# First layer: inputs transposed a step ahead, boundary sums added on VectorE, weight pieces moved, earliest slots for the experts' tiles

## What was changed

In the first layer, TensorE's transposes of the next step's input move ahead of the transposes of the hidden rows and of the up product, and ScalarE's and VectorE's copies of them move along. The three boundary tiles' results are copied to a buffer of their own, and VectorE adds them to the tiles of x before the first main tile is finished; the identity products that brought them into the down products' sums go, and so does the clearing of the buffer. The gathers of x run one step further ahead. Three weight units fewer are split in the first layer (`AHEAD` 12 to 9); these three (`LEAD`) are split during the shared tiles, ScalarE's half between the shared tiles' copies and VectorE's half behind them. The other fifteen follow the expert tiles in the numbers of `BESIDE`. The first tile of expert e gets no slot before `OPENS[e]` = 0, 1, 2, 3, 4, 5, 7, 15; slots left between belong to the expert before.

```diff
-AHEAD = 4 * UNITS
+AHEAD = 3 * UNITS
 
 OWN = 4
+
+OPENS = [RT - min((E - e) * TT, (TOPK * T + (E - e) * (P - 1)) // P) for e in range(E)]
+
+LEAD = UNITS
+BESIDE = [1, 2, 2, 2, 2, 1, 2, 0, 1, 0, 1, 0, 1]
+BESIDE += [0] * (RT - len(BESIDE))
...
-        fixes = aux[:, :].rearrange("p (t d) -> p t d", t=TT)
+        fixes = aux[:, 0:NF * D].rearrange("p (t d) -> p t d", t=NF)
...
+        def beside(k):
+            n = k - FIRST
+            at = AHEAD + LEAD + sum(BESIDE[:n])
+            return range(at, at + BESIDE[n]) if n < RT else ()
...
-            pool.memset(aux[:, :], 0.0).then_inc(s_zero, 1)
...
-                if i + 6 < NS:
+                if i < 0:
                     gather_x(i + 6)
+                if -1 <= i and i + 7 < NS:
+                    gather_x(i + 7)
                 if OWN <= i + 1 < AHEAD:
                     low(i + 1)
...
+                if s == NF + 4:
+                    act.wait_ge(s_fix, NF)
                 act.activation(normed[:, s % 2, :], x_rows(s), ACT.Identity, bias=shift[:, i % 2, 1:2],
...
             for i in range(-2, NS):
+                if 0 <= i + 1 < NS:
+                    input_high1(i + 1)
                 if 0 <= i - 1 < NS:
                     hidden_high1(i - 1)
                 if main(i - 3):
                     norm2(i - 3)
                 if 0 <= i < NS:
                     silu1(i)
-                if 0 <= i + 1 < NS:
-                    input_high1(i + 1)
...
             input_high(3)
+            high(AHEAD)
             take_shared(1)
             silu2(3)
             hidden_high(2)
+            high(AHEAD + 1)
             take_shared(2)
             hidden_high(3)
+            high(AHEAD + 2)
             take_shared(3)
             input_high(FIRST)
             input_high(FIRST + 1)
-            high(AHEAD)
             for k in range(FIRST, NK + 2):
                 ffn(k)
-                if AHEAD + k - (FIRST - 1) < NU:
-                    high(AHEAD + k - (FIRST - 1))
+                for n in beside(k):
+                    high(n)
...
                 if s < NF:
-                    if s == 0:
-                        dve.wait_ge(s_zero, 1)
-                    else:
-                        dve.wait_ge(s_x2, s)
-                    into = fixes[:, bass.ds(fix_tile[s], 1), :].rearrange("p a d -> p (a d)")
-                    dve.tensor_tensor(into, down1(s), into, ALU.add).then_inc(s_x2, 1)
+                    dve.tensor_copy(fixes[:, s, :], down1(s)).then_inc(s_x2, 1)
...
+            def add_fixes():
+                for s in range(NF, NS):
+                    dve.wait_ge(s_xg[s], 16)
+                dve.wait_ge(s_n1, NF + 4)
+                for b in range(NF):
+                    dve.wait_ge(s_x2, b + 1)
+                    if b:
+                        dve.wait_ge(s_fix, b)
+                    into = xa[:, bass.ds(fix_tile[b], 1), :].rearrange("p a d -> p (a d)")
+                    dve.tensor_tensor(into, fixes[:, b, :], into, ALU.add).then_inc(s_fix, 1)
+                dve.wait_ge(s_fix, NF)
...
             for i in range(-3, NS):
+                if i - 2 == NF:
+                    add_fixes()
                 if 0 <= i - 2 < NS:
                     finish1(i - 2)
+                if 0 <= i + 1 < NS:
+                    input_low1(i + 1)
                 if 0 <= i - 1 < NS:
                     hidden_low1(i - 1)
...
-                if 0 <= i + 1 < NS:
-                    input_low1(i + 1)
                 add_eps(i)
...
-                link(dve.tensor_tensor_scan(base[:, 1:E], ones8[:, 1:E], ntl[:, 0:E - 1], 0.0, ALU.mult, ALU.add))
+                dve.wait_ge(s_const, 9 + E)
+                link(dve.tensor_tensor_scan(base[:, 1:E], ntl[:, 0:E - 1], opens[:, 1:E], 0.0, ALU.add, ALU.max))
...
             hidden_low(3)
+            for n in range(AHEAD, AHEAD + LEAD):
+                low(n)
             input_low(FIRST)
             input_low(FIRST + 1)
...
                 ffn(k)
-                if AHEAD + k - FIRST < NU:
-                    low(AHEAD + k - FIRST)
+                for n in beside(k):
+                    low(n)
...
-                if main(s):
-                    if s == NF:
-                        pe.wait_ge(s_x2, NF)
-                    pe.matmul(down1(s), ident[:, :], fixes[:, s - NF, :], start=True, stop=False)
-                attend(down1(s), hidT_hi, hidT_lo, s, s_D1, first=not main(s))
+                attend(down1(s), hidT_hi, hidT_lo, s, s_D1)
...
             for i in range(-1, NS):
+                if 0 <= i + 1 < NS:
+                    transpose_in1(i + 1)
                 if 0 <= i - 1 < NS:
                     transpose_hid1(i - 1)
                 if 0 <= i < NS:
                     if i == 0:
                         pe.wait_ge(s_ctxlo, CE)
                     attend_up(i)
-                if 0 <= i + 1 < NS:
-                    transpose_in1(i + 1)
```

More of the change, by code:

```diff
@@ L45 @@
 NU = (E + 1) * UNITS
-AHEAD = 4 * UNITS
+AHEAD = 3 * UNITS
 OWN = 4
+OPENS = [RT - min((E - e) * TT, (TOPK * T + (E - e) * (P - 1)) // P) for e in range(E)]
+LEAD = UNITS
+BESIDE = [1, 2, 2, 2, 2, 1, 2, 0, 1, 0, 1, 0, 1]
+BESIDE += [0] * (RT - len(BESIDE))
+assert AHEAD + LEAD + sum(BESIDE) == NU
+assert all(AHEAD + LEAD + sum(BESIDE[:OPENS[e]]) >= (e + 2) * UNITS for e in range(E))
 fp32 = mybir.dt.float32
@@ L111, in build @@
         ones = sb("ones", [P, P], bf16)
-        ones8 = sb("ones8", [P, E])
+        opens = sb("opens", [P, E])
         spare = sb("spare", [P, -(-RT // NY), NY])
@@ L151, in build @@
         base = sb("base", [P, E])
-        fend = sb("fend", [P, E])
         slot_e = sb("slot_e", [P, TT, E])
@@ L188, in build @@
         at_ += E * TT
-        cmpj = aux[:, at_:at_ + RT * E].rearrange("p (r e) -> p r e", r=RT)
+        cmpj = aux[:, at_:at_ + RT * (E - 1)].rearrange("p (r e) -> p r e", r=RT)
         ps = es.enter_context(nc.psum_tensor("ps", [P, 8, 512], fp32))
@@ L209, in build @@
         s_xg = [sem(f"x_gathered{s}") for s in range(NS)]
-        s_zero = sem("fixes_zeroed")
+        s_fix = sem("fixes_added")
         s_st1, s_mv1, s_st2, s_mv2 = sem("stats1"), sem("mv1"), sem("stats2"), sem("mv2")
@@ L352, in _ @@
             pool.memset(minus_half[:, :], -0.5).then_inc(s_const, 1)
-            pool.memset(ones8[:, :], 1.0).then_inc(s_const, 1)
             pool.memset(taken[:, TT, :], 0.0).then_inc(s_const, 1)
@@ L357, in _ @@
             pool.memset(base[:, 0:1], 0.0).then_inc(s_const, 1)
+            for e in range(E):
+                pool.memset(opens[:, e:e + 1], float(OPENS[e])).then_inc(s_const, 1)
             def gather_x(s):
@@ L612, in order_tokens @@
                 dve.wait_ge(s_rank1, 1)
-                dve.wait_ge(s_const, 10)
+                dve.wait_ge(s_const, 9)
                 count = ps_r[:, 0:(TT + 1) * NF].rearrange("p (t e) -> p t e", e=NF)
@@ L856, in tile_experts @@
             def tile_experts():
-                link(dve.tensor_tensor(fend[:, :], base[:, :], ntl[:, :], ALU.add))
-                link(dve.tensor_tensor(cmpj, fend[:, :].unsqueeze(1).to_broadcast([P, RT, E]),
-                                       iota[:, 0:RT].unsqueeze(2).to_broadcast([P, RT, E]), ALU.is_le))
+                link(dve.tensor_tensor(cmpj, base[:, 1:E].unsqueeze(1).to_broadcast([P, RT, E - 1]),
+                                       iota[:, 0:RT].unsqueeze(2).to_broadcast([P, RT, E - 1]), ALU.is_le))
                 link(dve.tensor_reduce(tef[:, :], cmpj, AX, ALU.add))
-                dve.tensor_scalar(te[:, :], tef[:, :], float(E - 1), 1.0, ALU.min, ALU.add).then_inc(s_te, 1)
-                link(dve.tensor_scalar(need[:, :], tef[:, :], float(E - 1), float(AHEAD // UNITS - 2), ALU.min, ALU.max))
+                dve.tensor_scalar(te[:, :], tef[:, :], 1.0, None, ALU.add).then_inc(s_te, 1)
+                link(dve.tensor_scalar(need[:, :], tef[:, :], float(AHEAD // UNITS - 2), None, ALU.max))
                 dve.tensor_scalar(needi[:, :], need[:, :], float(UNITS), OWN - float(UNITS * (AHEAD // UNITS - 2)), ALU.mult,
@@ L951, in _, with products @@
         def _(pe):
-            def products(out, terms, done, first=True):
+            def products(out, terms, done):
                 n = len(terms) * 3
@@ L956, in products @@
                     for a, b in ((ah, bh), (ah, bl), (al, bh)):
-                        last = pe.matmul(out, a, b, start=first and q == 0, stop=q == n - 1)
+                        last = pe.matmul(out, a, b, start=q == 0, stop=q == n - 1)
                         q += 1
@@ L970, in _, with attend @@
             experts1 = {}
-            def attend(out, hi, lo, s, done, first=True):
+            def attend(out, hi, lo, s, done):
                 if s < NF:
@@ L976, in attend @@
                     cols = bass.ds(experts1[s] * D, D)
-                products(out, [(both(hi, lo, s % 2, k), (ctx_hi[:, k, cols], ctx_lo[:, k, cols])) for k in range(KD)], done,
-                         first)
```

(2 more changed lines are left out.)

## The computation

```python
# x: (4, 256, 256), ids: (4, 256), ctx: (4, 256, 256); all float32
def layer1(h, ids):                    # 4 experts, each one 256x256 matrix, ctx[e], used for all three products
    expert = minimum(clip(ids, 0, 12499) // 3125, 3)      # one expert for a token
    for e in range(4):
        y = (silu(h @ ctx[e].T) * (h @ ctx[e].T)) @ ctx[e].T   # up and gate have the same matrix
        out = where(expert == e, y, out)
    return out

def layer2(h):                         # 8 experts of width 341, the best 2 of each token, and a shared expert
    shared = silu(h @ sw1.T) * (h @ sw3.T) @ sw2.T
    p, i = top_k(softmax(h @ wr.T), 2)
    return shared + sum over the 2 of (p / sum(p)) * (silu(h @ ew1[i].T) * (h @ ew3[i].T)) @ ew2[i].T

x = x + layer1(layernorm(x), ids)
x = x + layer2(layernorm(x))
```

## Where the time went without the edit

| | |
|---|---|
| time, median of 3 runs | 195.74 us (194.94 to 196.46) |
| the profiled execution's own time | 196.35 us |
| its span in the profile | 194.5 us |
| TensorE busy (matmul) | 156.3 us, 80% |
| VectorE busy | 117.2 us, 60% |
| GpSimd busy | 105.0 us, 54% |
| ScalarE busy | 92.5 us, 48% |
| mean granted TensorE clock | 0.95 |
| the chain that ended last | TensorE 61%, VectorE 12%, DMA 8%, GpSimd 5%, ScalarE 5%, issue 5% |

### Its profile

The page is one execution under the profiler, slowest core; times in us unless marked ns, Lnnn a source line. Parts: engine busy times, 40 slices in busy tenths (PEclk is TensorE's granted clock), DMA queues, the critical chain, the costliest instruction groups (busy, mean ns, idle before and its releaser), DMA issues.

```text
span 194.5 us, 3901 instructions
## 1 busy us (share of the span) xinstructions
PE 156.3 (80%) x1128; PEld 148.0 (76%) x1128; DVE 117.2 (60%) x328; ACT 92.5 (48%) x214; POOL 105.0 (54%) x148
## 2 busy tenths in 40 slices
PE   4406988579989977599999999999999999996200
PEld 4304977479978876489999999999999999995200
DVE  4856887946875789346656655665443343437830
ACT  3416766468864332356656666565443443422000
POOL 7378879975893017851664665656644123112760
PEclk9999999958999999999999999999999999999755
DMA  4933453363522700315565757661332211128520
GB/s 139 286 100 118 135 123 116 99 174 110 177 72 76 250 5 0 111 54 157 144 188 142 222 150 192 184 178 62 68 94 82 85 56 40 45 68 287 212 98 10
DMA packets 15313, 23.85 MB, mean 123 GB/s; under 512 B 2336, under 2 KB 10912, under 8 KB 15296
## 3 DMA queue, kind: packets, MB, share of 16 engines
q1 hardware_dynamic: 12176, 15.10, 26.5%
q0 software_dynamic: 3120, 8.52, 14.8%
HBM read 18.51 MB, written 5.11 MB: 121 GB/s over the span
## 4 chain that ended last, share of the span: by engine, by line
PE 61%; DVE 12%; DMA 8%; POOL 5%; ACT 5%; issue 5%; SPq 1%; POOLq 1%; DVEq 0%
PE ps L957 49%; PE ps L964 9%; DMA stage<-expert_rows_by_choice 3%; POOL out L443 3%; DMA rows<-in_x,src 2%; DVE stats L661 2%; DMA stage<-in_w 2%; DVE ve L702 2%; DMA expert_rows_by_choice<-h,dst 1%; ACT silu L479 1%; PE ps L1123 1%; DVE aux L838 1%; POOL w_lo L388 1%; PE ps L1010 1%; DVE inT_lo L716 1%
## 5 line engine op out<-in xcount | busy, mean ns | idle before, releaser
L957 PE MATMUL ps<-w_hi,inT_hi 128*128 (+2 forms) x146 | 50.8, 348 | 4.3 <-DVE inT_lo L716 3.0
L957 PE MATMUL ps<-w_hi,inT_lo 128*128 (+2 forms) x146 | 46.9, 321 | 0.0
L957 PE MATMUL ps<-w_lo,inT_hi 128*128 (+2 forms) x146 | 46.9, 321 | 0.0
L957 PE MATMUL ps<-w_hi,hidT_hi 128*128 (+1 forms) x115 | 37.4, 325 | 4.0 <-DVE hidT_lo L746 2.3
L417 POOL DMA_INDIRECT rows<-h_rows,src x23 | 22.2, 967 | 25.1 <-PE ps L964 22.8
L751 DVE TENSOR_TENSOR hid<-silu,ps 128x342 f32<-128x342 f32 x31 | 15.8, 510 | 30.9 <-ACT silu L508 30.9
L957 PEld LDWEIGHTS ps<-w_hi,inT_hi 128*128 128x128 f32 x146 | 28.5, 196 | 7.3 <-issue 4.4
L508 ACT ACTIVATE silu<-ps 128x342 f32<-128x342 f32 x31 | 14.2, 457 | 39.7 <-PE ps L957 37.4
L957 PE MATMUL ps<-w_hi,hidT_lo 128*128 (+1 forms) x115 | 32.9, 286 | 0.0
L957 PE MATMUL ps<-w_lo,hidT_hi 128*128 (+1 forms) x115 | 32.8, 286 | 0.0
L957 PEld LDWEIGHTS ps<-w_lo,inT_hi 128*128 128x128 f32 x146 | 28.8, 197 | 0.0
(11 more groups left out here) (153 smaller groups left out, 274.4 us busy)
## 6 DMA issues: line engine op xcount, KB each, us to landing
stage<-in_w SPq DMA_DIRECT2D x18, 342.0 KB, 3.4
stage<-in_w SPq DMA_DIRECT2D x9, 384.0 KB, 4.2
xa<-in_ctx SPq DMA_DIRECT2D x4, 256.0 KB, 3.8
h_rows<-h SPq DMA_DIRECT2D x8, 128.0 KB, 2.8
rows<-h_rows SPq DMA_DIRECT2D x8, 128.0 KB, 2.2
aux<-expert_rows_by_choice SPq DMA_DIRECT2D x4, 256.0 KB, 6.0
stage<-expert_rows_by_choice SPq DMA_DIRECT2D x4, 256.0 KB, 6.2
rows<-h_rows,src POOLq DMA_INDIRECT x23, 2.9
```

The lines of the kernel that those rows point to most:

```text
L957: last = pe.matmul(out, a, b, start=first and q == 0, stop=q == n - 1)
```

## On the chip

Change in run time: +2.1%.

The changed kernel takes 199.38 us (199.07 to 199.45, 4 runs), the kernel before beside it 195.68 us (194.94 to 196.46). The ratio is 1.0209, with a 95% interval of 1.0169 to 1.0249: 3.7 us slower. Its profiled execution took 199.07 us, with a span of 197.2 us against 194.5 us.

A forecast was written before the change was run, and what follows sets the result against it. The prediction took the first layer, up to about 58 us, as eleven steps held by a ring through several engines. 1.8 + 1.5 + 0.8 + 1.0 - 1.4 - 0.5 = 3.2 us gave 192.5 us, range 189.0 to 196.0.

The forecast's parts named there:

- That fits into a tile, but barely: minus 0.5 us: Behind the first layer: three more VectorE pieces in shared tiles, two per early expert tile, were to cost 0.5 us.
- The strongest way to the other side: Expert tiles: two pieces outrun three staging buffers, five tiles lose about 1 us each, near 198 us; slower by over 1%: 0.11.
- I give 0.3 us a step to about six steps: 1.8 us: First layer: transposing a step ahead removes the wait for the transposed input, then VectorE's passes set the pace; gain 1.8 us.
- I count 1.5 us: First layer: sixteen identity products, 5.2 us busy, leave TensorE, half of that in steps where it is full; gain 1.5 us.
- 0.8 us: Near the first layer's end: loads of the three removed GpSimd weight pieces no longer hold up ScalarE; gain 0.8 us.
- 1.0 us: First layer: VectorE's single 2.5 us stall beside GpSimd's weight pieces was to be relieved; gain 1.0 us.
- Minus 1.4 us: First layer: three boundary-sum additions of 0.42 us and their waits enter VectorE's queue in one step; loss 1.4 us.

## Afterwards

### Why the prediction was wrong

The measured time, 199.38 us, lies above the range and on the other side of 195.7 us. The main cause of the loss is the weight part, that is, three weight pieces more behind the first layer, up to two beside an expert tile, and the earliest slots. Alone it made the kernel 1.6% slower (198.24 against 195.02 us); without it the changed kernel was only 0.9% slower than before (196.66 us); and with its two costs taken away, the work still on VectorE, 0.5% (196.49 against 195.63 us, with two of GpSimd's additions put one gather later and one piece beside each of fifteen tiles).

The miss, 6.9 us, is larger than this loss. The first layer was to gain 3.7 us (1.8 + 1.5 + 0.8 + 1.0 - 1.4); in the profiles it ends 0.5 us later, which is 4.2 us of the miss, though that end is read from one execution of each kernel and moves between executions. Behind the first layer 0.5 us of loss was set and 2.3 us came, 1.8 us more. So the gain failed in the first layer, and the weight part made a loss of it.

*The step that made the loss: "That fits into a tile, but barely: minus 0.5 us".* It measured 2.5 us in the traces, in two terms: 1.16 us in front of the first expert tile and 1.35 us among the tiles. For the first, I had put three pieces of 0.89 us into the shared tiles because VectorE mostly idles there. It does: before, it is idle for 2.53 us at that place, and with the collision away the three took 2.51 us. But GpSimd adds the shared tiles' results in just that stretch, and the third piece took 2.38 us instead of 0.95. The difference, 1.42 us, is the length of GpSimd's two additions, 1.42 us; put one gather later, they left the piece at 0.955 us and the stretch 1.24 us shorter. I had looked at VectorE's idle time and not at who else works in it. The Trainium skill, page "SBUF — State Buffer", section "Who interferes with whom", says that a VectorE instruction with two SBUF inputs contends with a GpSimd instruction that reads SBUF, and that one of the two is blocked for as long as the other lasts. The trace agrees: the weight piece, with both inputs in SBUF, grew by the length of the additions, while a low half of the transposed input, with one input in PSUM, took 0.42 us beside the same additions (85.23 to 86.67 us) once they had been moved:

```profile
85.41 0.42 DVE L767 TENSOR_TENSOR inT_lo<-ps,inT_hi 128x256 fp32r<-128x256 f32 x1 [1.02 <-ACT inT_hi L519]
```

By that section of the Trainium skill the one that issues first keeps the ports and the other is blocked. The trace has starts and not issues: VectorE's piece is recorded as starting first, 81.73 against 81.86 us, and is the one that grew, so the records don't show that order.

*"The strongest way to the other side": two pieces a tile outrun three staging buffers.* It happened, but in a few tiles: ScalarE waited 3.2 us for loads, and the chain of after has holes in TensorE's work (start us, us, what; "issue" is time in which TensorE waited for nothing that the profile shows):

```profile
103.35 1.06 PE ps L986 x9
104.41 0.27 issue
104.68 0.41 PE ps L993 x2
...
107.39 1.07 PE ps L986 x9
108.47 0.49 issue
108.96 0.41 PE ps L993 x2
```

Behind each "issue" stand two transposes that elsewhere fit in behind the products before; the two tiles took 4.06 and 4.28 us instead of 3.5. The rows to be transposed were not late, as their gathers had been issued over 10 us earlier (at 90.6 and 94.2 us). What came late was VectorE: ScalarE waited 0.90 us for a load and made the high half at 99.61 us, VectorE made its low half at 100.42 us, and only behind that the low half of the hidden rows, done 1.33 us into the tile instead of 0.93 in the tile before. In the weight part alone the same chain is plainer: ScalarE waited 2.47 us for one load (until 99.29 us), TensorE then stood idle for 0.85 us behind VectorE's low half of the hidden rows and 0.76 us in an "issue", and the tile took 5.57 us. That a load opened the holes of after too is read from this order of work; no run changed the loads alone. The stretch of tiles lost 1.35 us in all, not the 5 us of the warning. A load took 3.7 us to land (4.2 for the larger pieces), a high half 0.8 us and a low half 0.87 us. By these a buffer is free again after about 5.4 us, and three buffers give two pieces each 3.6 us, an estimate just above a tile's 3.5 us; any other delay then falls on ScalarE's queue, which takes its work in order. With one piece a tile the wait was gone and the stretch took 90.18 us instead of 91.32.

*"I give 0.3 us a step to about six steps: 1.8 us" for the transposes ahead.* Alone they made no difference that the runs resolve (ratio 0.9983, 0.9944 to 1.0022). The first five steps of after took 3.17 us on average, those of before 3.30: 0.13 us each. The 3.0 us of waits for the transposed input did go, but 2.6 us of waits for the normalized rows came in their place, in the first two steps. In the others VectorE's own passes set the pace, as the prediction had said (in one step of after's chain: statistics 0.43, a weight piece 0.78, a copy 0.34, a low half 0.42 us); what it had wrong is the 0.3 us a step that this pace was to leave.

*"I count 1.5 us" for the identity products.* They left TensorE (156.3 to 152.6 us busy), but the full steps, up products 7 to 10 (counted from 0), took 3.27 us each instead of 3.33. Even that flatters after, as the clock was at half until 45.5 us in before; the last two, at full clock in both, took 3.06 us each instead of 2.93. TensorE's work was not what held them: the chain goes through GpSimd's normalization, one of its weight pieces and ScalarE's second normalization there:

```profile
48.26 0.67 POOL rstd L396
49.21 1.79 POOL w_lo L401
51.22 0.54 POOL rstd L396
52.07 0.61 ACT h L486
```

*"0.8 us" for loads that hold up ScalarE near the layer's end.* This one mostly held: the chain of before has 3.28 us of a load there, that of after has none, and the last step of the layer took 5.48 us instead of 6.02. With the weight part alone it took 5.84 us, so not all of it is the loads'.

*"1.0 us" for a stall of VectorE beside GpSimd's pieces.* The stall of before was a tiny VectorE instruction, 2.49 us long beside a GpSimd piece of 1.82 us (both timelines of before):

```profile
35.45 2.49 DVE L702 TENSOR_SCALAR ve<-mv 128x2 f32<-128x2 f32 x1
36.09 1.82 POOL L388 TENSOR_TENSOR w_lo<-stage,w_hi 128x768 fp32r<-128x768 f32 x1
```

In after the same kind of piece meets the additions of the boundary sums instead. VectorE's and GpSimd's timelines of after:

```profile
32.71 0.15 DVE L727 TENSOR_SCALAR ve<-mv 128x1 f32<-128x1 f32 x1
34.61 0.43 DVE L704 TENSOR_TENSOR xa<-aux,xa 128x256 f32 x1 [1.74 <-DMA xa<-in_x,src]
35.25 1.94 DVE L704 TENSOR_TENSOR xa<-aux,xa 128x256 f32 x1 [0.22 <-DVE xa L704]
37.40 0.42 DVE L704 TENSOR_TENSOR xa<-aux,xa 128x256 f32 x1 [0.21 <-DVE xa L704]
37.86 0.43 DVE L693 TENSOR_TENSOR xa<-ps,xa 128x256 f32<-128x256 f32 x1
38.20 0.41 DVE L741 TENSOR_TENSOR inT_lo<-ps,inT_hi 128x256 fp32r<-128x256 f32 x1
38.53 0.41 DVE L731 TENSOR_TENSOR hidT_lo<-ps,hidT_hi 128x256 fp32r<-128x256 f32 x1
```
```profile
35.11 1.80 POOL L401 TENSOR_TENSOR w_lo<-stage,w_hi 128x768 fp32r<-128x768 f32 x1
```

*"Minus 1.4 us" for the three additions.* VectorE waits 1.74 us for the last gather of x, then needs 3.2 us for three additions of 0.43 us, because the second is held beside GpSimd's piece; only then come the low halves that TensorE has waited for, 5.36 us in one piece:

```profile
39.00 0.58 PE L986 MATMUL ps<-w_hi,hidT_hi 128*128 x1 [5.36 <-DVE hidT_lo L731]
```

So the additions and their waits took 5.0 us of VectorE's queue (32.86 to 37.82 us) where 1.4 was set: the sum had three additions of 0.42 us and next to nothing for the wait for the gather and for the piece that the second one met. From up product 5 to 7 after takes 11.38 us against 10.06, 1.3 us more, because the stall of before went and a longer hole came. This is the net of two terms that were set at 1.0 - 1.4 = -0.4 us; that it looks like the 1.4 is luck.

The account: 2.3 us behind the first layer and 0.5 us in it are, rounded, the 2.7 us of the spans; the other 1.0 us lies between the executions that were profiled and the medians (196.35 against 195.68 us, 199.07 against 199.38 us). What each part costs in the first layer is not settled beyond that.

### What to carry to other kernels

Idle time of an engine is only free for work that meets nobody there: before VectorE is given elementwise work with both inputs in SBUF, look at what GpSimd runs in that stretch. Before doubling a stream through n buffers, divide the whole cycle of a buffer (load, every pass over it, next load) by n and compare it with the time of a step; here 5.4 us by three against 3.5 us for two pieces was too close. A wait taken out of a ring is worth only its distance to the next one, so look up what the moved instruction itself waits for.

### What was not expected of the hardware

In two profiled executions, those of the changed kernel with GpSimd's additions put later and of the same with one weight piece a tile, the granted clock fell between 64 and 68 us, where the other profiles show full clock at the same place in the program. Stretches of after (us; then busy time and count of PE, PEld, DVE, ACT, POOL; granted clock; DMA share, GB/s):

```profile
64.00:66.00 2.00, 2.00 (x14) 2.00 (x15) 1.50 (x11) 0.28 (x1) 0.00 (x0) 1.00 0.89 234
66.00:68.00 2.00, 2.00 (x25) 1.88 (x24) 1.47 (x6) 0.84 (x2) 0.00 (x0) 1.00 0.94 313
```

and of after with GpSimd's additions later:

```profile
64.00:66.00 2.00, 2.00 (x11) 2.00 (x12) 1.53 (x11) 0.14 (x1) 0.00 (x0) 0.66 0.91 233
66.00:68.00 2.00, 2.00 (x17) 1.76 (x16) 0.46 (x1) 0.21 (x1) 0.00 (x0) 0.50 0.88 294
```

0.50 is 1.2 GHz of the 2.4 GHz. It cost 1.34 us (13.80 to 15.14 us from the second layer's first up product to shared tile 3). The code up to there is the same in both, and TensorE was busy for 1.42 of the 2 us before (62 to 64 us) in both, so the rows don't say why it fell in one and not in the other. A profile that has such a stretch hides a gain of its size. The clock also goes with the spread between executions of one kernel: over the runs of the kernel before beside the experiments, those with a mean granted clock of 0.950 or 0.951 took 195.2 to 196.9 us, and those with 0.959 to 0.970 took 194.0 to 195.1 us, but for one of 195.85.
